# Second attention's weights prepared late in the first stretch, and the first row's term transfers divided over two DMA queues

**Profiler page.** One profiled execution on the slowest core, in us unless ns is written; L12 is line 12 of the kernel. 1 busy time (PEld: TensorE's weight loads), 2 busy tenths in 40 slices (PEclk: granted clock), 3 DMA queues, 4 the chain that ended last, 5 costly groups with the idle time before them and its releaser, 6 DMA issues.

```text
span 1264.3 us, 20021 instructions
## 1 busy us (share of the span) xinstructions
PE 1021.1 (81%) x7121; PEld 520.7 (41%) x7121; DVE 786.8 (62%) x1785; ACT 641.5 (51%) x1581; POOL 424.9 (34%) x512
## 2 busy tenths in 40 slices
PE   2588846889999878999988887999988847998754
PEld 1122321233455332455445442355444447455544
DVE  4789347983777678760787667862577562467431
ACT  1177612776266344677167434686257514257423
POOL 3000020300776304000776502200485630487411
PEclk7578955899999875799999775799999968999957
DMA  5300063000013000320103000230100005100052
GB/s 154 96 3 3 10 184 59 2 2 11 0 35 76 1 2 9 125 86 10 31 26 93 1 1 2 83 106 32 32 1 10 1 6 209 32 1 10 1 192 63
DMA packets 54305, 56.83 MB, mean 45 GB/s; under 512 B 13688, under 2 KB 46016, under 8 KB 53440
## 3 DMA queue, kind: packets, MB, share of 16 engines
q1 hardware_dynamic: 53184, 53.47, 14.3%
q0 software_dynamic: 1024, 2.10, 0.6%
HBM read 43.16 MB, written 16.20 MB: 47 GB/s over the span
## 4 chain that ended last, share of the span: by engine, by line
PE 50%; DVE 21%; ACT 10%; issue 8%; POOL 4%; DMA 4%; SPq 3%; POOLq 0%; ACTq 0%; DVEq 0%
PE ps L1583 8%; DVE mx L969 8%; PE ps L1566 5%; PE ps L1612 5%; PE ps L1625 5%; PE ps L1645 4%; PE ps L1655 4%; PE ps L1404 3%; PE ps L1500 3%; ACT PROB L1261 2%; PE ps L1415 2%; PE ps L1398 2%; PE ps L1541 2%; ACT PROB L1303 2%; DMA qst<-mrow 2%
## 5 line engine op out<-in xcount | busy, mean ns | idle before, releaser
L969 DVE TENSOR_REDUCE mx<-ps 128x1 f32<-128x512 f32 x512 | 323.7, 684 | 90.3 <-PE ps L1541 88.1
L1261 ACT ACTIVATE PROB<-ps 128x512 f32<-128x512 f32 x512 | 276.6, 602 | 166.1 <-PE ps L1566 164.4
L577 POOL TENSOR_SCALAR PROB<-PROB,rsum 128x128 f32<-128x128 f32 (+3 forms) x224 | 229.8, 1038 | 72.4 <-DVE rsum L1102 72.0
L1303 ACT ACTIVATE PROB<-ps,mx 128x128 f32<-128x128 f32 (+3 forms) x256 | 133.1, 527 | 165.6 <-DVE mx L1097 163.9
L1583 PE MATMUL ps<-PROB,v 128*32 128x256 f32 x2048 | 184.2, 452 | 3.0 <-ACT OREG L1270 2.6
L1541 PE MATMUL ps<-kst,qst 24*128 24x512 bf16 x512 | 158.9, 477 | 34.1 <-DVE mx L969 26.6
L1566 PE MATMUL ps<-qst,kst 27*128 27x512 bf16 x512 | 142.3, 450 | 39.3 <-ACT PROB L1261 22.8
L558 POOL CAST mparts<-mx 128x16 bf16<-128x16 f32 x32 | 7.0, 218 | 449.4 <-DVE mx L969 427.1
L1097 DVE TENSOR_REDUCE mx<-ps 128x1 f32<-128x128 f32 (+3 forms) x256 | 113.0, 483 | 64.4 <-PE ps L1628 64.2
L1645 PE MATMUL ps<-cst,PROB 128*128 128x128 f32 x640 | 114.2, 298 | 38.5 <-ACT PROB L1318 13.5
L1625 PE MATMUL ps<-MREG,QREG 64*128 64x384 f32 (+3 forms) x512 | 106.9, 495 | 0.0
(11 more groups left out here) (217 smaller groups left out, 1379.6 us busy)
## 6 DMA issues: line engine op xcount, KB each, us to landing
wexp<-expert_rows SPq DMA_DIRECT2D x44, 514.0 KB, 5.2
qk_terms<-RREG SPq DMA_DIRECT2D x48, 128.0 KB, 2.1
kst<-qk_terms SPq DMA_DIRECT2D x16, 192.0 KB
qst<-qk_terms SPq DMA_DIRECT2D x16, 192.0 KB
RREG<-sorted_x SPq DMA_DIRECT2D x4, 704.0 KB, 4.7
sorted_y<-RREG SPq DMA_DIRECT2D x4, 704.0 KB, 3.9
expert_rows<-in_L_ffn_W_dram SPq DMA_DIRECT2D x1, 2048.0 KB
expert_rows<-in_L_ffn_W_dram SPq DMA_DIRECT2D x4, 512.0 KB
```

The costliest lines, as they stand in the source:

```text
L577: pool.tensor_scalar(tile, tile, rsum1[:, 2 * v + half:2 * v + half + 1], None, ALU.mult).then_inc(scaled1, 1)
L969: dve.tensor_reduce(mx0[:, ga % 2, col:col + 1], ps[:, max_bank(k, MAX_SLOT[n]), :], AX, ALU.max, negate=True).then_inc(slot0_free, 1)
L1261: act.activation(prob0[:, s % 2, q % 4, q % 8 // 4], ps[:, s0_banks[q % len(s0_banks)], :], ACT.Exp, scale=float(HD0) ** -0.5).then_inc(ex ...
L1303: act.activation(prob1[:, half, at:at + w], ps[:, a1_bank(v, half), 0:w], ACT.Exp, bias=mx1[:, col:col + 1], accum_out=sum1[:, col:col + 1 ...
```

**Old kernel.**

| what | value |
|---|---|
| median of 3 runs (lowest to highest) | 1262.83 us (1258.26 to 1266.27) |
| profiled execution, own time | 1266.14 us |
| its span | 1264.3 us |
| mean granted TensorE clock | 0.843 |
| busy: PE, DVE, ACT, POOL | 81%, 62%, 51%, 34% |
| chain that ended last: PE, DVE, ACT, issue | 50%, 21%, 10%, 8% |
| store of one term, issue to landing, median | 2.1 us |
| last split of the first row's keys on POOL (L555) | 13.21 us, for 1.15 us |
| load issues of kst and of qst (4 each, SyncE) | from 21.84 us for 1.54, from 23.43 us for 1.59 |

**Computes.**

```python
def _L0_attn_ref(x, w_qkv, wo, lambda_q1, lambda_q2, lambda_k1, lambda_k2, norm_w):
    qkv = x @ w_qkv
    q, k, v = jnp.split(qkv, 3, axis=-1)                  # 16 heads of 8
    q, k, v = (to_heads(q), to_heads(k), to_heads(v))
    q1, q2 = jnp.split(q, 2, axis=-1)
    k1, k2 = jnp.split(k, 2, axis=-1)
    a1 = jax.nn.softmax(jnp.einsum('bhsd,bhtd->bhst', q1, k1) * scale, axis=-1)
    a2 = jax.nn.softmax(jnp.einsum('bhsd,bhtd->bhst', q2, k2) * scale, axis=-1)
    lam = jnp.exp(jnp.dot(lambda_q1, lambda_k1)) - jnp.exp(jnp.dot(lambda_q2, lambda_k2)) + LAMBDA_INIT
    a = a1 - lam * a2
    ...

def _L0_ffn_ref(x, w_gate, w_up, w_down):                 # every weight and input through fp4_quant_dequant
    ...

def _L1_attn_ref(x, Wq, bq, Wk, bk, Wv, bv, Wo, bo):
    q = _rotary((x @ Wq + bq).reshape(b, s, 16, 64))      # t * cos + rotated t * sin
    k = _rotary((x @ Wk + bk).reshape(b, s, 4, 64))
    ...

x = _layernorm(x + _L0_attn_ref(x, ...)); x = _layernorm(x + _L0_ffn_ref(x, ...))
x = _layernorm(x + _L1_attn_ref(x, ...)); x = _layernorm(x + _L1_ffn_ref(x, ...))
```

**Patch.** The twelve VectorE operations that scale and rotate Wq, Wk and their biases go into a function that is called in `overlap(-1)` at step (14, 0), when the maxima of this stretch are all taken. `wk_in` is placed at another part of PROB, which the first attention's probabilities don't use. For the first row alone, SyncE stores and loads only the query terms; ScalarE issues the six stores of key terms, waits for all twelve stores, and issues the four loads of `kst`, all ahead of the exponential of the lambdas. The later rows stay as they were.

```diff
--- before.py
+++ after.py
@@ -260,7 +260,7 @@
         probT = PROB[:, 2 * PW:2 * PW + 4 * TW].rearrange("p (s h n) -> p s h n", s=2, h=2)
         w_in = PROB[:, 0:1120]
         w_qn = PROB[:, 1120:2240]
-        wk_in = PROB[:, 7168:7424]
+        wk_in = PROB[:, 9600:9856]
         masks_in = PROB[:, 7712:8480].rearrange("p (a m n) -> p a m n", a=2, m=3)
         lam_in = PROB[:, 7680:7712].rearrange("p (a n) -> p a n", a=4)
         upper_in = PROB[:, 8480:8608]
@@ -429,7 +429,7 @@
             def store_parts(k):
                 if k:
                     sp.wait_ge(terms_in, 16 * 2 * HF * k)
-                for c, part in enumerate((Q_PART, K_PART)):
+                for c, part in enumerate((Q_PART, K_PART) if k else (Q_PART,)):
                     sp.wait_ge(parts_ready, 2 * k + c + 1)
                     for t in range(NTERM):
                         dst = terms_dram[c, t].rearrange("d j g n -> (j g) d n")
@@ -439,7 +439,7 @@
             def load_terms(k):
                 if k:
                     sp.wait_ge(av0_done, 32 * k)
-                for c, dst in ((1, kst), (0, qst)):
+                for c, dst in ((1, kst), (0, qst)) if k else ((0, qst),):
                     for j in range(HF):
                         src = terms_dram[c].rearrange("t d j g n -> j (t d) g n")[j]
                         sp.dma_start(dst[32 * j:32 * j + M_ROW], src).then_inc(terms_in, 16)
@@ -736,22 +736,24 @@
             setup(dve.tensor_tensor(blk(w_in), blk(w_in), q_sc[:, 0, 0:70].rearrange("p (b a) -> p b a", a=1).broadcast_to([P, 70, QB]), ALU.mult)); settle_setup()
             quantised[0] = n_setup[0]
 
-            dve.wait_ge(qk_in, 16 * n_loads[1])
-            wq_h = wq_sb[:, :, :].rearrange("p u (h a d) -> p u h a d", a=2, d=D1 // 2)
-            setup(dve.tensor_scalar(wq_sb[:, 0], wq_sb[:, 0], D1 ** -0.5, None, ALU.mult))
-            setup(dve.tensor_scalar(bqk[:, :, 0:8], bqk[:, :, 0:8], D1 ** -0.5, None, ALU.mult))
-            settle_setup()
-            setup(dve.tensor_scalar(wq_h[:, 1, :, 0], wq_h[:, 0, :, 1], -1.0, None, ALU.mult))
-            setup(dve.tensor_copy(wq_h[:, 1, :, 1], wq_h[:, 0, :, 0]))
-            wk_h = wk_in[:, :].rearrange("p (g a d) -> p g a d", a=2, d=D1 // 2)
-            for i in range(2):
-                to = wk_sb[:, :, :, i, :].rearrange("p u g (a d) -> p u g a d", a=2)
-                setup(dve.tensor_copy(to[:, 0], wk_h))
-                setup(dve.tensor_scalar(to[:, 1, :, 0], wk_h[:, :, 1], -1.0, None, ALU.mult))
-                setup(dve.tensor_copy(to[:, 1, :, 1], wk_h[:, :, 0]))
-            setup(dve.tensor_scalar(bqk[:, 1], bqk[:, 1], rot_sign, None, ALU.mult))
-            settle_setup()
             lam_ready[0] = lam_at
+
+            def second_weights():
+                dve.wait_ge(qk_in, 16 * n_loads[1])
+                wq_h = wq_sb[:, :, :].rearrange("p u (h a d) -> p u h a d", a=2, d=D1 // 2)
+                setup(dve.tensor_scalar(wq_sb[:, 0], wq_sb[:, 0], D1 ** -0.5, None, ALU.mult))
+                setup(dve.tensor_scalar(bqk[:, :, 0:8], bqk[:, :, 0:8], D1 ** -0.5, None, ALU.mult))
+                settle_setup()
+                setup(dve.tensor_scalar(wq_h[:, 1, :, 0], wq_h[:, 0, :, 1], -1.0, None, ALU.mult))
+                setup(dve.tensor_copy(wq_h[:, 1, :, 1], wq_h[:, 0, :, 0]))
+                wk_h = wk_in[:, :].rearrange("p (g a d) -> p g a d", a=2, d=D1 // 2)
+                for i in range(2):
+                    to = wk_sb[:, :, :, i, :].rearrange("p u g (a d) -> p u g a d", a=2)
+                    setup(dve.tensor_copy(to[:, 0], wk_h))
+                    setup(dve.tensor_scalar(to[:, 1, :, 0], wk_h[:, :, 1], -1.0, None, ALU.mult))
+                    setup(dve.tensor_copy(to[:, 1, :, 1], wk_h[:, :, 0]))
+                setup(dve.tensor_scalar(bqk[:, 1], bqk[:, 1], rot_sign, None, ALU.mult))
+                settle_setup()
 
             each = lambda t: t.rearrange("p (t a) -> p t a", a=1).broadcast_to([P, NT, NE])
             every = lambda t: t.rearrange("p (a n) -> p a n", a=1).broadcast_to([P, NT, NE])
@@ -979,6 +981,8 @@
                 for s, c in steps(r):
                     if k < BATCH:
                         maxima0(s, c, k)
+                    if r < 0 and (s, c) == (14, 0):
+                        second_weights()
                     if 0 <= r < BATCH:
                         ffn_stream(s, c, r)
                     if 0 <= i < BATCH:
@@ -1345,6 +1349,13 @@
             turn_next(0)
             high_of_next(0, 0, 6)
             high_of_next(0, 1, 7)
+            act.wait_ge(parts_ready, 2)
+            for t in range(NTERM):
+                act.dma_start(terms_dram[1, t].rearrange("d j g n -> (j g) d n"), split[:, 1, K_PART[t]]).then_inc(parts_out, 16)
+            act.wait_ge(parts_out, 16 * 2 * NTERM)
+            for j in range(HF):
+                src = terms_dram[1].rearrange("t d j g n -> j (t d) g n")[j]
+                act.dma_start(kst[32 * j:32 * j + M_ROW], src).then_inc(terms_in, 16)
             act.wait_ge(setup_dve, lam_ready[0])
             act.activation(lam_s[:, 2:4], lam_s[:, 0:2], ACT.Exp).then_inc(setup_act, 1)
```

**Estimate beforehand.** The prediction took VectorE's program order ahead of the first score maximum to bound the start. An earlier first maximum, carried rigidly to the end, gave 1262.8 - 6.3 = 1256.5 us, with a range of 1250 to 1262 us.

**Outcome.** About level: a run takes 0.37% less time than it did.

The time after is 1260.70 us (median of 22 runs, 1256.28 to 1264.52), that of before, measured beside it, 1265.94 us (median of 22 runs, 1258.26 to 1270.69). The ratio is 0.9963, with a 95% interval of 0.9952 to 0.9973, that is 3.4 to 6.1 us faster, 4.7 in the middle. The profiled execution took 1259.51 us with a span of 1257.7 us; its granted clock is 0.841, that of before 0.843.

The account below looks back on a forecast made before the run.

Parts of the forecast that it names:

- The bound at the start: Before the first score maximum: VectorE's program order, 13.8 us waiting for bias loads plus 2.7 us preparing weights, delays it to 41.85 us.
- The work costs nothing in its new place: Ahead of VectorE's copy at 139.23 us: the 2.7 us of weight preparation fit into 4.51 us of idling.
- The divided queues hide their own gain: At the start: terms could land near 32.5 us, but ScalarE's exponential comes 6.8 us later, so TensorE begins scores about 34.9 us.
- The landing of the terms: Start of the kernel: with stores split six and six over two queues, loads could land near 32.5 us.
- The shift is carried to the end: After the first maximum: later stages should shift rigidly, so the whole 6.3 us saved reaches the end.
- the base of the sum: Whole kernel: the time before the change, taken as 1262.8 us, from which the forecast gain was subtracted.
- The gain term: On the path that sets the end: first maximum at about 35.5 instead of 41.85 us, 6.3 us saved.
- The way to the other side: At the start: exponential near 31 us, first maximum about 44 us, 2 us later than before, 1265 us; no separate chance given.

**Why the prediction was right in the mechanism and low in the number.**

**What made the kernel faster.** VectorE takes its first score maximum at 35.03 us in place of 41.85, because the twelve operations that prepare the second attention's weights, and the 13.8 us of waiting for their bias loads, no longer stand ahead of it. With this move alone, and all transfers on SyncE's queue, the first maximum fell at 34.57 us and the kernel took 0.9943 of its time (0.9921 to 0.9965). With the divided queues alone it took 0.9985 (0.9963 to 1.0007). With the whole change and VectorE held so that the first maximum came at 42.16 us again, it took 0.9989 (0.9969 to 1.0009).

**The bound at the start: right.** The prediction said that VectorE's program order, a wait for small loads and then 2.7 us of work, sets the first maximum, while the score products are ready at 33.94 us. After the change this wait is gone and the products set it.

**The work costs nothing in its new place: right.** The prediction put the weights' preparation, 2.7 us, into an idle time of VectorE late in the first stretch. It runs from 127.33 to 129.97 us, and VectorE then still idles 2.01 us for TensorE.

**The divided queues hide their own gain: right, with sizes off.** The prediction had the exponential of the lambdas late by 6.8 us, since ScalarE first issues its transfers and waits for their stores, and TensorE free for the scores at 34.9 us instead of when the terms land. Measured are 6.2 us (15.44 to 21.64) and 34.32 us, so the first maximum came at 35.03 and not at 35.5. The landing of the terms was put at 32.5 us. In a variant with the exponential moved ahead of ScalarE's wait for the stores it could be read: 33.07 us, only 0.87 us earlier than before, though the first load was issued 1.95 us earlier and the last issue ended 3.33 us earlier. Why so little of that arrived is not shown. The Trainium skill, "DMA: Bandwidth & Descriptors", section "Issuing engines are not separate DMA queues", says that transfers of all issuing engines run interleaved on the same 16 DMA engines and that several issuers save only issuing time; this case's traces agree in part: issuing ended 3.33 us earlier and the loads landed only 0.87 us earlier, while the interleaving itself is not seen in them. On balance the division costs: the first maximum comes 0.46 us later with it (35.03 against 34.57 us). In the variant with the exponential ahead of the wait it comes at 33.76 us, which is what the division can give once the hold is shortened.

**Why a wait on ScalarE reaches VectorE and TensorE.** ScalarE idles 10.48 us ahead of the exponential, which needed only a sum that was ready at 15.35 us. VectorE waits 6.61 us for it, then does its chain of quantising, which ends at 31.56 us; TensorE turns the result, ScalarE copies it until 34.26 us, and the first product starts at 34.32. The Trainium skill, "PSUM — Partial Sum Buffer", section "Engine vs sequencer instructions", says that the queues of ScalarE and VectorE are strictly first in, first out; the trace agrees, as the exponential stood behind load issues that ended at 21.60 us.

**The shift is carried to the end: right for a large shift, not settled to a microsecond or two for this one.** The prediction let the whole 6.3 us reach the end. The first maximum came 6.82 us earlier, and the measured gain was 4.7 us (3.4 to 6.1), which leaves both 6.3 and 6.82 outside. In a second comparison, with 6 runs beside 11, the same kernel measured 0.9939 (0.9921 to 0.9958), 7.7 us. Weighed by the width of their intervals the two give 5.4 us (4.3 to 6.6), an estimate. With VectorE held so that the first maximum came 34.0 us later than in the whole change, the time grew by 35.3 us. And in the eight profiles, whose first maxima lie between 33.76 and 69.15 us, the way from there to the fetch at the end of the first stretch took 94.3 to 97.1 us: 95.7 before, 95.2 and 97.1 in the two profiles of the whole change, 95.4 with VectorE held longest. Over the variants the time follows the first maximum (the change of time is the ratio minus one, times 1266 us):

| variant | first maximum against before, us | time against before, us (interval) |
|---|---|---|
| whole change, VectorE held until 69.15 us | +27.3 | +28.6 (+26.3 to +30.9) |
| whole change, VectorE held until 42.16 us | +0.3 | -1.4 (-3.9 to +1.1) |
| queues divided alone | -1.6 | -1.9 (-4.7 to +0.9) |
| whole change, first comparison | -6.8 | -4.7 (-6.1 to -3.4) |
| whole change, again | -6.7 | -7.7 (-10.0 to -5.3) |
| preparation moved alone | -7.3 | -7.2 (-10.0 to -4.4) |
| whole change, exponential ahead of the wait | -8.1 | -9.5 (-12.9 to -6.1) |

**The step that failed: the base of the sum, and with it the number.** The prediction took 6.3 us from 1262.83 us, the median of three runs that spread over 8 us, and came to 1256.5. With 22 runs, these three among them, the median of before is 1265.94 us, 3.1 us higher. The time after was 1260.70, 4.2 us above the forecast. Of these 3.1 are the base, and 1.1 the gain, which was 5.2 us by the difference of the medians (4.7 by the ratio) where 6.3 were forecast. The forecast range, 1250 to 1262 us, held the time because it was wide; the time lies 1.3 us below its upper end. The gain term came short although its first part, the lead of the first maximum, was larger than forecast (6.8 against 6.3), so what fell short, if it is not scatter, lies behind the first maximum. The three runs were not a wrong measurement but a small one, and their spread was named in the prediction for its range only, while the middle was left where it was. Why the gain of the first comparison came out smaller than the 6.8 us of the first maximum stays open at the level of one or two microseconds; the second comparison came out larger, and the two intervals overlap narrowly (0.9952 to 0.9958).

**The way to the other side** (1265 us) was a hold of ScalarE so long that the exponential comes near 31 us. It came at 21.64; each issue on ScalarE's queue took 0.65 us beside SyncE's 0.66, and before the change SyncE alone took 0.64.

**What to carry to other kernels.**

Ahead of a packed stretch, look for work in program order whose result is needed only much later, and put it where the same engine idles anyway: the wait counts with it, here 13.8 us of waiting against 2.7 us of work, and what can be won is capped by the next thing that the stretch waits for. Before a second engine is given transfers to issue, look for the compute instruction behind them and for who waits for it; a transfer's issue can stand ahead of it, but a wait for a landing should stand behind it. When the forecast effect is smaller than the spread of the runs at hand, forecast the difference and widen the base: here the base was 3.1 us off and the effect 5.

**What the runs showed that was not expected.**

One and the same kernel kept its start within about 0.1 us and then spread by several. The whole change was profiled twice: the first maximum fell at 35.03 and 35.14 us, the fetch at the end of the first stretch at 130.25 and 132.20 us, and the spans were 1257.7 and 1263.7 us. Over its 22 runs the spans lay between 1254.5 and 1262.7 us, with mean granted clocks from 0.851 down to 0.837 and a correlation of -0.81 between the two, about 6.4 us for 0.01 of clock. This is a correlation and not a cause shown. A difference of two traces, end to end, says nothing about an effect of 5 us, while the same two traces give the start of the first maximum to a tenth of a microsecond.
